# Attention scores computed transposed, key by query, with row shifts from a pass over the leading halves

**Trace summary.** One profiled execution on the slowest core, in us unless ns is written; L12 is line 12 of the kernel. 1 busy time (PEld: TensorE's weight loads), 2 busy tenths in 40 slices (PEclk: granted clock), 3 DMA queues, 4 the chain that ended last, 5 costly groups with the idle time before them and its releaser, 6 DMA issues.

```text
span 2466.5 us, 37743 instructions
## 1 busy us (share of the span) xinstructions
PE 2386.2 (97%) x13136; PEld 1710.3 (69%) x13136; DVE 1885.9 (76%) x3052; ACT 1441.6 (58%) x2618; POOL 271.4 (11%) x633
## 2 busy tenths in 40 slices
PE   8999999979999999999999999999999999988995
PEld 6888878856666666666666666666666666667774
DVE  4444433348898988888888888888888888866776
ACT  4333223346776766767777677777777777654331
POOL 1000001100101101011011010110100101012000
PEclk9999999989999999999999999999999999999997
DMA  7454345432212122121221212212122111117331
GB/s 243 157 179 145 126 114 168 145 108 66 87 39 74 57 70 75 48 79 48 66 70 48 70 47 67 70 48 70 44 70 70 48 55 42 41 63 225 94 94 35
DMA packets 162754, 213.89 MB, mean 87 GB/s; under 512 B 20836, under 2 KB 117252, under 8 KB 162596
## 3 DMA queue, kind: packets, MB, share of 16 engines
q1 hardware_dynamic: 152068, 174.48, 22.6%
q0 software_dynamic: 10528, 37.37, 4.9%
HBM read 145.46 MB, written 66.35 MB: 86 GB/s over the span
## 4 chain that ended last, share of the span: by engine, by line
PE 88%; DVE 5%; DMA 4%; ACT 2%; issue 2%; POOL 0%; SPq 0%; POOLq 0%; DVEq 0%; ACTq 0%
PE out_acc L899 24%; PE projected L44 19%; PE probs_t_psum L861 16%; PE scores_a L877 13%; PE scores_b L877 10%; PE attn_acc L1607 4%; DMA raw_area<-heads_scratch 2%; DVE block_mins L1045 1%; DVE keys_pair L1101 1%; PE gate_up_psum L1581 1%; DMA keys_scratch<-kv_slots 0%; DVE o_split L1546 0%; DMA raw_context<-in_ctx 0%; PE down_psum L1594 0%; ACT probs L942 0%
## 5 line engine op out<-in xcount | busy, mean ns | idle before, releaser
L861 PE MATMUL probs_t_psum<-ident,probs 128*128 128x128 f32 (+1 forms) x3840 | 1017.2, 273 | 7.1 <-DVE probs_t L1067 7.0
L899 PE MATMUL out_acc<-probs_t,values_pair 128*128 128x512 f16 (+1 forms) x2880 | 887.5, 379 | 2.0 <-DVE out_rows_b L1095 1.5
L962 ACT ACTIVATE probs_t<-probs_t_psum 128x512 f16<-128x512 f32 (+1 forms) x960 | 556.8, 594 | 344.2 <-PE probs_t_psum L861 344.2
L1067 DVE SCALAR_TENSOR_TENSOR probs_t<-probs_t_psum,probs_t 128x512 f16<-128x512 f32 (+1 forms) x960 | 634.3, 683 | 91.8 <-ACT probs_t L962 89.3
L861 PEld LDWEIGHTS probs_t_psum<-ident,probs 128*128 128x128 f32 (+1 forms) x3840 | 538.9, 141 | 109.9 <-DVE probs_t L1067 17.1
L877 PE MATMUL scores_a<-keys_pair,queries_pair 128*128 128x512 f16 x1536 | 467.3, 382 | 18.7 <-ACT probs L942 10.5
L899 PEld LDWEIGHTS out_acc<-probs_t,values_pair 128*128 128x128 f16 (+1 forms) x2880 | 282.4, 98 | 212.8 <-issue 2.4
L877 PE MATMUL scores_b<-keys_pair,queries_pair 128*128 128x512 f16 (+1 forms) x1536 | 397.6, 341 | 0.3 <-ACT probs L952 0.3
L942 ACT ACTIVATE probs<-scores_a,row_shifts,score_scales 128x1024 f32<-128x1024 f32 x256 | 308.2, 1204 | 134.9 <-DVE row_shifts L1049 133.3
L1045 DVE TENSOR_REDUCE block_mins<-scores_a 128x1 f32<-128x1024 f32 x256 | 312.7, 1221 | 61.5 <-PE scores_a L877 61.4
L952 ACT ACTIVATE probs<-scores_b,row_shifts,score_scales 128x833 f32<-128x833 f32 x256 | 267.9, 1046 | 6.7 <-DVE row_shifts L1059 6.5
(11 more groups left out here) (178 smaller groups left out, 2229.2 us busy)
## 6 DMA issues: line engine op xcount, KB each, us to landing
row_factors<-row_factor_scratch SPq DMA_DIRECT2D x64, 512.0 KB, 4.0
queries_scratch<-q_rows SPq DMA_DIRECT2D x32, 512.0 KB, 2.9
queries_pair<-queries_scratch SPq DMA_DIRECT2D x64, 256.0 KB, 2.7
heads_scratch<-out_rows SPq DMA_DIRECT2D x64, 256.0 KB, 4.2
raw_area<-heads_scratch SPq DMA_DIRECT2D x64, 256.0 KB, 2.7
fresh_area<-keys_scratch SPq DMA_DIRECT2D x16, 929.0 KB, 5.1
values_scratch<-kv_slots SPq DMA_DIRECT2D x56, 256.0 KB
fresh_area<-values_scratch SPq DMA_DIRECT2D x16, 896.0 KB
```

Of the source, the lines that this page charges most:

```text
L861: ins = nc.tensor.transpose(tb[0:n, m % TB, u * P:(u + 1) * P], pf[:, UNITS * (g % 2) + u, c * P:c * P + n], ident[:])
L899: last = nc.tensor.matmul(oacc[:], vs[0:n, j % 2, a, c, :], pt[0:n, m % PT, b, :], start=c in (0, HALF) and k == 0, stop=c in (HALF - 1, C ...
L962: nc.scalar.activation(pt[0:n, m % PT, HI, :], tb[0:n, m % TB, :], ACT.Copy, scale=P_SCALE).then_inc(hi_done, 1)
L1067: nc.vector.scalar_tensor_tensor(out=pt[0:n, m % PT, LO, :], in0=tb[0:n, m % TB, :], scalar=P_SCALE, in1=pt[0:n, m % PT, HI, :], op0=ALU.m ...
```

**Old kernel.**

- median time: 2471.29 us (2470.02 to 2473.72)
- time of the profiled execution: 2468.05 us, its span 2466.5 us
- PE busy: 2386.2 us (97%), 13136 matmuls
- DVE busy: 1885.9 us (76%)
- ACT busy: 1441.6 us (58%)
- POOL (GpSimd) busy: 271.4 us (11%)
- mean granted clock of TensorE: 0.988 of full speed
- chain that ended last: PE 88%, DVE 5%, DMA 4%, ACT 2%
- of it: products L899, transposes L861, scores L877: 24%, 16%, 23% of the span

**Computes.**

```python
# x: (4, 256, 512), ctx: (4, 1601, 512); 32 query heads, 4 key/value heads, head size 128
hidden = concatenate([ctx, latents], axis=1)            # 1857 keys in each batch entry
q = (latents @ Wq).reshape(b, 256, 4, 8, 128)
k = (hidden @ Wk).reshape(b, 1857, 4, 128)
v = (hidden @ Wv).reshape(b, 1857, 4, 128)
scores = einsum('bqhgd,bkhd->bhgqk', q, k) / sqrt(128)
attn = softmax(scores)                                  # over the 1857 keys
out = einsum('bhgqk,bkhd->bqhgd', attn, v).reshape(b, 256, 32 * 128) @ Wo
```

**Patch.** Scores are now made with keys on the partitions: for each chunk of 128 keys, three matmuls give the scores of 512 queries, in one of two banks of PSUM. The transposes of the probabilities fall away. A row minimum across partitions is not to be had in this layout, so two groups ahead of the rest a pass over the leading halves alone makes each unit's scores with queries on the partitions, in four banks of PSUM (1858 columns, 4 matmuls), and one DVE operation over 1857 columns takes the minimum. A fixed headroom is added, the shifts go through device memory to be spread over the partitions, and DVE subtracts them from each chunk of scores (PSUM to SBUF). ACT then takes the exponential of the chunk and the leading half of it; GpSimd (POOL) takes the remainder, which DVE did before. The product with the values has queries on the output's partitions: for each unit 15 chunks of three matmuls of 128 or 129 columns, with the probabilities as the weights. A column of ones beside the values gives the row sum; DVE inverts it and ACT scales the unit's output. The stored heads therefore have queries in rows, and `output` turns each of the 64 groups by four float32 transposes on PE before it splits them.

The core of the diff:

```diff
 VSTEPS = 5
 KSTEPS, KSTEP = 4, 512
-P_SCALE = 2.0 ** 14
-BCOLS = KEYS - 1024
+HEADROOM = 64.0
+PARTS = ((0, 4), (4, 8), (8, 12), (12, CHUNKS))
...
+        sa = stack.enter_context(nc.psum_tensor("lead_scores", [P, 2048], F32))
+        sc = stack.enter_context(nc.psum_tensor("scores_t", [P, SRING, 512], F32))
+        oacc = stack.enter_context(nc.psum_tensor("out_acc", [P, 2, 512], F32))
...
+            def lo_part(m):
+                g, c = m // CHUNKS, m % CHUNKS
+                n = rows_of(c)
+                pool.wait_ge(hi_done, m + 1)
+                nc.gpsimd.tensor_tensor(pt[0:n, g % 2, c, LO, :], pe_[0:n, m % ERING, :], pt[0:n, g % 2, c, HI, :], ALU.subtract).then_inc(lo_done, 1)
...
+            def spread_shifts(g):
+                sp.wait_ge(m_done, UNITS * (g + 1))
+                sp.dma_start(r_scr[g].rearrange("u q -> q u"), mrow[:, g % 2], allow_slow_non_contiguous=True).then_inc(m_st[g % 2], 16)
+                sp.wait_ge(m_st[g % 2], 16 * (g // 2 + 1))
+                wait(sp, ev_done, CHUNKS * (g - BRING + 1))
+                sp.dma_start(mb[:, g % BRING], r_scr[g].rearrange("u q -> (u q)").partition_broadcast(P)).then_inc(mb_ld[g % BRING], 16)
...
+            def lead_scores(n):
+                g, u, j = n // UNITS, n % UNITS, n // (UNITS * HEAD)
+                if u == 0:
+                    pe.wait_ge(q_ld[g % QRING], 32 * (g // QRING + 1))
+                    if g % HEAD == 0:
+                        pe.wait_ge(k_hi, KSTEPS * (j + 1))
+                wait(pe, min_done, n)
+                for lo in range(0, KCOLS, 512):
+                    cols = min(512, KCOLS - lo)
+                    last = nc.tensor.matmul(sa[:, lo:lo + cols], queries(g)[:, HI, u * P:(u + 1) * P], ks[:, j % 2, HI, lo:lo + cols], start=True, stop=True)
+                last.then_inc(lead_done, 1)
+            def scores_t(m):
...
-                n = rows_of(c)
-                ins = nc.tensor.transpose(tb[0:n, m % TB, u * P:(u + 1) * P], pf[:, UNITS * (g % 2) + u, c * P:c * P + n], ident[:])
...
+                j, n = g // HEAD, rows_of(c)
+                if c == 0 and g % HEAD == 0:
+                    pe.wait_ge(k_lo, KSTEPS * (j + 1))
+                wait(pe, ev_done, m - SRING + 1)
+                for k, (a, b) in enumerate(PAIRS):
+                    last = nc.tensor.matmul(sc[0:n, m % SRING, :], ks[:, j % 2, a, c * P:c * P + n], queries(g)[:, b, :], start=k == 0, stop=k == 2)
+                last.then_inc(st_done, 1)
...
+            def products(n, part):
+                g, u, j = n // UNITS, n % UNITS, n // (UNITS * HEAD)
+                first, end = PARTS[part]
+                if part == 0:
+                    if u == 0 and g % HEAD == 0:
+                        pe.wait_ge(v_lo, VSTEPS * (j + 1))
+                    wait(pe, o_taken, n - 1)
+                pe.wait_ge(lo_done, CHUNKS * g + end)
+                for c in range(first, end):
+                    r = rows_of(c)
+                    for term, (p, rhs, cols) in enumerate(((HI, vhi, D + 1), (HI, vlo, D), (LO, vhi, D + 1))):
+                        last = nc.tensor.matmul(oacc[:, n % 2, 0:cols], pt[0:r, g % 2, c, p, u * P:(u + 1) * P], rhs[0:r, j % 2, c, 0:cols],
+                                                start=c == 0 and term == 0, stop=c == CHUNKS - 1 and term == 2)
+                if part == 3:
+                    last.then_inc(pv_done, 1)
...
+                ahead, behind = lead(i, u), product(i, u)
+                for k in range(4):
+                    m = chunk(i, u, k)
+                    if m is not None:
+                        scores_t(m)
+                    if behind is not None:
+                        products(behind, k)
+                    if k == 0 and ahead is not None:
+                        lead_scores(ahead)
...
+            def exp(m):
+                b, n = m // (CHUNKS * HEAD * KVH), rows_of(m % CHUNKS)
+                act.wait_ge(ev_done, m + 1)
+                wait(act, lo_done, m - ERING + 1)
+                nc.scalar.activation(pe_[0:n, m % ERING, :], dt[0:n, m % DRING, :], ACT.Exp, scale=sh.score_scale[0:n, B + b:B + b + 1]).then_inc(e_done, 1)
...
+            def hi_part(m):
+                g, c = m // CHUNKS, m % CHUNKS
+                n = rows_of(c)
+                act.wait_ge(e_done, m + 1)
+                if c == 0:
+                    wait(act, pv_done, UNITS * (g - 1))
+                nc.scalar.activation(pt[0:n, g % 2, c, HI, :], pe_[0:n, m % ERING, :], ACT.Copy).then_inc(hi_done, 1)
+            def take_out(n):
...
                 g, u = n // UNITS, n % UNITS
+                act.wait_ge(rk_done, n + 1)
...
-                nc.scalar.activation(pf[:, n % (2 * UNITS), 0:1024], sa[:], ACT.Exp, bias=shift[:, g % 2, u, 0:1], scale=sh.score_scale[:, B + n // (HEAD * KVH):B + n // (HEAD * KVH) + 1],
-                                     accum_out=sums[:, g % 2, u, 0:1]).then_inc(ea_done, 1)
...
+                nc.scalar.activation(ob[:, g % 2, u, :], oacc[:, n % 2, 0:D], ACT.Copy, scale=rk[:, n % 4:n % 4 + 1]).then_inc(o_taken, 1)
...
-                nc.vector.tensor_reduce(mins[:, n % 2, 0:1], sa[:], AX.X, ALU.min).then_inc(amin_done, 1)
-                dve.wait_ge(amin_done, n + 1)
+            def least(n):
+                dve.wait_ge(lead_done, n + 1)
+                nc.vector.tensor_reduce(mins[:, n % 2:n % 2 + 1], sa[:, 0:KEYS], AX.X, ALU.min).then_inc(min_done, 1)
+            def row_shift(n):
+                g, u, b = n // UNITS, n % UNITS, n // (UNITS * HEAD * KVH)
+                dve.wait_ge(min_done, n + 1)
...
-                nc.vector.scalar_tensor_tensor(out=pt[0:n, m % PT, LO, :], in0=tb[0:n, m % TB, :], scalar=P_SCALE, in1=pt[0:n, m % PT, HI, :],
-                                               op0=ALU.mult, op1=ALU.subtract).then_inc(lo_done, 1)
...
+                nc.vector.tensor_tensor(mrow[:, g % 2, u:u + 1], mins[:, n % 2:n % 2 + 1], lift[:, b:b + 1], ALU.add).then_inc(m_done, 1)
...
+            def shifted(m):
+                g, c = m // CHUNKS, m % CHUNKS
+                n = rows_of(c)
+                if c == 0:
+                    dve.wait_ge(mb_ld[g % BRING], 16 * (g // BRING + 1))
+                dve.wait_ge(st_done, m + 1)
+                wait(dve, e_done, m - DRING + 1)
+                nc.vector.tensor_tensor(dt[0:n, m % DRING, :], sc[0:n, m % SRING, :], mb[0:n, g % BRING, :], ALU.subtract).then_inc(ev_done, 1)
+            def factor(n):
+                dve.wait_ge(pv_done, n + 1)
...
+            def slot(i, u):
+                ahead = lead(i, u)
+                if before(i, u) is not None:
+                    factor(before(i, u))
+                for k in range(4):
+                    m = chunk(i, u, k)
+                    if k == 3:
+                        if ahead is not None:
+                            row_shift(ahead)
+                        if i == -LEAD:
+                            lo_of_keys(0, u)
+                        if k_piece(i, u):
+                            lo_of_keys(*k_piece(i, u))
+                        if v_piece(i, u):
+                            lo_of_values(*v_piece(i, u))
+                    if m is not None:
+                        shifted(m)
+                    if k == 0 and ahead is not None:
+                        least(ahead)
...
-                nc.scalar.activation(os_[:, r % OS, HI, :], oraw[:, r % 2, :], ACT.Copy, scale=1.0 / P_SCALE).then_inc(o_hi, 1)
+                nc.scalar.activation(os_[:, r % OS, HI, :], ot[:, r % 2, :], ACT.Copy).then_inc(o_hi, 1)
...
-                nc.vector.scalar_tensor_tensor(out=os_[:, r % OS, LO, :], in0=oraw[:, r % 2, :], scalar=1.0 / P_SCALE,
-                                               in1=os_[:, r % OS, HI, :].bitcast(F32), op0=ALU.mult, op1=ALU.subtract).then_inc(o_lo, 1)
+                nc.vector.tensor_tensor(os_[:, r % OS, LO, :], ot[:, r % 2, :], os_[:, r % OS, HI, :].bitcast(F32), ALU.subtract).then_inc(o_lo, 1)
...
+            def transpose_heads(b, r):
+                pe.wait_ge(o_ld[r % 2], 128 * b + 16 * (r // 2 + 1))
+                wait(pe, o_lo, PIECES * b + (r - 1))
+                for u in range(UNITS):
+                    last = nc.tensor.transpose(ot[:, r % 2, u * P:(u + 1) * P], oraw[:, r % 2, u * P:(u + 1) * P], ident32[:])
+                last.then_inc(ot_done, 1)
...
+                    if r in splits:
+                        transpose_heads(*splits[r])
```

More of the change, by code:

```diff
@@ L727, in wait, with queries, chunk, lead @@
                 eng.wait_ge(s, value)
[L729 to L735, removed]
+        def queries(g):
+            return sh.q16[:, g % QRING] if g % QRING < 2 else qx[:, g % QRING - 2]
+        def chunk(i, u, k):
+            c = 4 * u + k
+            return CHUNKS * i + c if 0 <= i < GROUPS and c < CHUNKS else None
+        def lead(i, u):
+            return UNITS * (i + LEAD) + u if 0 <= i + LEAD < GROUPS else None
+        def product(i, u):
```

(127 more changed lines are left out.)

330 lines of the change are left out of this document (81 added, 249 removed).

**Outcome.** The kernel now needs 0.54% more time.

The changed kernel takes 2484.32 us (median of 6 runs, 2480.14 to 2490.03) beside 2470.76 us of the kernel before (6 runs, 2468.92 to 2473.72): a ratio of 1.0054, 95% interval 1.004 to 1.0068. It is slower by half a per cent, where some 90 us less were forecast.

What follows compares the result with a forecast made beforehand. PE was taken to bound the attention and still set the pace after the change. Groups (about -102 us), output transposes (+28) and start and end (-15) summed to -89 us: 2382 us predicted, range 2325 to 2460.

Steps and rivals of the forecast that it cites:

- a group of 24.1 us in place of 25.7: In the attention: each group takes 24.1 us instead of 25.7, so 64 groups save about 102 us.
- start and end of the attention: Start pays some 20 us for two groups of minima; no softmax-bound first group, shorter last one: 15 us back net.
- the output stage's transposes: In the output stage: 256 float32 transposes on PE at about 0.11 us add 28 us, little of it hidden.
- PE's work in a group falls to 23.2 us: In the attention: score matmuls 9.8 us, products 10.3, leading pass 3.1, the 60 transposes gone: 23.2 us a group.
- in each unit PE waits a little: In the attention: PE sets the pace but waits a little in each unit, putting the group at 24.1 us.
- The one wait that it priced: In each attention unit: with two score banks, the third chunk after a minimum needs the minimum and a subtraction finished first.
- small work: In the attention: the rest of DVE's work beside four minima and 15 subtractions, about 22 us a group in all.
- The strongest way to the other side: In the attention: waits among four engines make a group 26.4 us, the kernel near 2530 us; chance of slower 0.17.

**Why the prediction was wrong.**

The prediction had three terms: a group of 24.1 us in place of 25.7 (-102 us), start and end of the attention (-15 us), and the output stage's transposes (+28 us). By the two traces the terms are 64 x (25.45 - 25.7) = -16, +1.5 and +33 us. With 2.5 us by which the attention's first matmul came earlier (531.3 against 533.8 us), that is the 16.3 us between the spans of 2466.5 and 2482.8 us.

- **That PE's work in a group falls to 23.2 us: right.** The traces show 23.1 us, and with both waits taken out of the order of the instructions the kernel ran 23.1 us a group, PE busy 599.49 of 600 us.
- **That in each unit PE waits a little, for a group of 24.1 us: the step that failed.** The one wait that it priced, the score bank behind the long minimum, came out at its size: with DVE taking each piece one unit later and this wait left in, most groups took 24.0 us. The prediction gave no working for its 0.9 us, so that is partly luck. What it left out was the order in which DVE takes the pieces of the next head's keys and values. It had counted them as work only, inside the "small work" of a sum of 22 us for DVE. But 9 of 16 units hold one, ahead of the fourth chunk's subtraction, and DVE stood some 1.2 us in front of it until ACT, in its own order, came to the leading half; ACT was late because its exponential before that waits for the subtraction behind the minimum. A sum of busy times cannot show that: DVE's 484 us in 600 look like room.
- **The main cause of the measured outcome is these two waits, in a ring of two score banks.** The timeline has PE waiting 0.30 us for a bank behind the minimum, and 0.62 us for the one behind a piece. Taking the pieces one unit later brought the kernel from 2484 to 2423 us; moving the leading pass ahead of PE's first quarter of products brought it to 2433; both together to 2346, 0.951 (0.949 to 0.952) of the kernel before. Left in, they took 2.3 us of the 2.6 us by which PE's work in a group had fallen, and the 16 us that were left of the 102 could not pay for the 33 us of the output stage.
- **Which part of a piece costs, DVE's wait for ACT or the length of the operation, is open.** With the pieces moved behind the fourth chunk's subtraction, the remainder of values still took 1.11 us, its unit 6.23 us instead of 6.80, and the kernel 2432 us. So a piece costs because it stands ahead of that subtraction. With the pieces ahead of it but one unit later, there was no wait and the operation took 0.61 us: both causes went at once. In the changed kernel the wait is 1.1 to 1.3 us and the lengthening beside GpSimd 0.4 to 0.5 us, while a unit with a piece is 0.5 to 0.7 us longer than one without. So either could be most of it.
- **The start and the end, forecast to give back 15 us net: wrong by 17 us.** From the first leading pass at 531.3 us to the first transposed scores at 560.4 pass 29 us, not 20: each of the eight leading passes but the first waits for the minimum of the unit before, since there is one set of four banks, and takes 1.73 us where it takes 0.95 later (granted clock 0.74 from 500 to 560 us, with PE idle between the passes). Then the first group's scores are made with no products beside them for 28 us, until the first product at 588.3. In all, the way from the first matmul to the first product grew by 23 us, and from there to the last product some 22 us came back beyond what the groups gained.
- **The output stage, forecast to add 28 us by its transposes: right in its term.** Without the transposes the kernel took 2456 us, 28 us less; the stage as a whole grew by 33, and what makes the rest is open. So even with no transposes it would have been only 0.6% under the kernel before, and the transposes are what took it past.
- **The strongest way to the other side was named, and was the right one in kind** (slower had a chance of 0.17): engines tied by rings of two to four buffers, with waits that add up to 26.4 us a group. It came to 25.45.

The Trainium skill, in "TensorE: Matmul & The Clock Gate", section "Back-to-back issue gap", gives some 81 ns for each matmul of 128 columns in a stream in which each has its own weights. By it the 180 products of a group would be 14.6 us (an estimate from that page), and a group some 27.5 us with the scores and the leading pass as measured. The trace does not agree: 12 such products took 0.68 us, 57 ns each.

**What to carry to other kernels.**

When a change brings four engines within some 20% of each other (19 to 23.2 us a group by the forecast here), the sum of each engine's work says only what is possible; what comes is set by the order of the instructions, and every operation has to be asked what it waits for and what stands behind it. Work that is not urgent (the next head's operands) belongs where its input has long been made, here one unit later: that edit cost nothing and gave 61 us. Between a long operation that frees a buffer and the matmul that needs it, PE must have more work queued than the operation and its followers take: 3.35 us in place of 2.65 us, against some 3 us, was worth 51 us alone and 78 more on top of the other.

**What the hardware showed that was not expected.**

- An operation of DVE with both inputs in SBUF is held up by an operation of GpSimd that is under way. In the changed kernel the remainder of the keys began at 1706.56 us, 0.57 us into a 1.16 us subtraction on GpSimd, and took 1.14 us, ending 0.55 us after GpSimd did; without GpSimd it took 0.74 us. The same for values took 1.11 us beside GpSimd and 0.61 us without it. DVE's subtraction with one input in PSUM took 662 to 693 ns throughout, with GpSimd busy 406 of 600 us. The Trainium skill says so in "SBUF — State Buffer", section "Who interferes with whom": a DVE instruction with two SBUF inputs contends with a GpSimd instruction that reads SBUF, over a shared pair of ports that is an exclusive lock. The trace agrees.
- On ACT a pass of 512 columns from SBUF took 713 ns as the exponential (float32 result) and 613 ns as the copy of the leading half (float16 result). Neither the function nor the type of the result is needed for the 0.1 us: the copy of the next head's keys, also from SBUF to float16, took 706 ns. The exponential and that copy read a scale factor for each partition, the copy of the leading half does not. From PSUM it is the same in the kernel before: 595 ns with a constant as the scale, 688 ns for the queries' copy with a factor for each partition.
